# A decoder kernel on eight cores: summing the scan's states by transposes that add up in PSUM, and weights stored by partition

## The chip, the cores and the metric

The kernel runs on all eight NeuronCores of one Trainium2 chip, as one program. Each core computes two of the sixteen sequences; the weights are the same for all, and each core loads them for itself. The metric is the time of one execution in microseconds on the device, of the slowest core. In what follows PE is TensorE, ACT is ScalarE, DVE is VectorE, POOL is GpSimd and SP the queue from which all transfers are issued. PSUM is the memory into which PE writes its products, in eight banks of 128 partitions times 512 fp32 numbers.

## The reference

A decoder of six steps, each followed by a layer norm over x plus the step's result: self-attention with rotary embedding and capped scores, cross-attention on a context, a mixture of experts, a selective scan, a second cross-attention with normed queries and keys, and a linear layer with ternary weights. All is fp32. A core's x is 2 x 128 x 512. The change's main part is in the fourth step:

```python
delta = softplus(x @ W_delta_1 @ W_delta_2 + b_delta_2)      # x: conv and silu of resid_norm @ W_in, 1024 channels
Bm = x @ W_B                                                 # 16 states
Cm = x @ W_C
A = -exp(A_log)

def step(h, inp):                                            # over the 128 tokens
    d_l, B_l, C_l, x_l = inp
    A_bar = exp(d_l[:, :, None] * A)
    h = h * A_bar + (d_l * x_l)[:, :, None] * B_l[:, None, :]
    y_l = einsum('ben,bn->be', h, C_l)                       # the sum over the 16 states
    return (h, y_l)

y_skip = (y + x * W_D) * silu(resid_norm @ W_skip)
return resid + y_skip @ W_out
```

## The kernel before

**Stages.** Each step is a stage (`stage_self_attention` L160, `stage_cross_attention` L527, `stage_experts` L999, `stage_selective_scan` L1375, `stage_normed_attention` L1990, which also does the last layer). `program` (L2547) lays out one on-chip arena, issues the first loads (`load_start`, L2636), and gives each engine its part of each stage in turn. The order on every engine is written out by hand: an engine's queue is strictly in order, and a semaphore wait holds everything behind it. A `reused` call (L54) is such a wait, for a buffer to come free.

**Units of the scan.** Channels lie on partitions, 128 of the 1024 at a time: 8 tiles for each of 2 sequences, 16 units, numbered i = 0 to 15 (`FINAL` is 15). A unit's state is 128 partitions x 16 states x 128 tokens; three such buffers go round (`STATES`). For unit i:
- POOL multiplies delta times x with B into the state buffer (`make_inputs`, L1976), once unit i-2 is weighed and `y_summed` says that the sum of unit i-3 is done with that buffer.
- ACT computes the decays exp(delta A) in four pieces of four states into three PSUM banks that go round (`decays`, L1725; a piece waits for the DVE scan that frees its bank).
- DVE runs four scans of 4 x 128 numbers each (`scan`, L1865), multiplies all with C (`weigh`, L1873), and before that gates the sum of unit i-2 (`gate_y`, L1884).
- PE adds x times W_D, a product with a diagonal matrix (`skip_term`, L1581), and then the 16 states, each by a product with the identity as stationary operand and the state as the moving one, all into one quarter bank `ps[:, Y_BANK[i % 2], 0:TOK]` (`sum_states`, L1590). An fp32 product shows as two MATMUL instructions. A transpose (`turn`, L109, recorded at L112) shows as one.

**What stands between.** In PE's loop, ahead of the sum of unit i, stand output products of earlier units (`OUT_AT`, `project_out`, L1601, from unit 5 on) and key/value projections of the next stage (`KV_AT`, `project_kv`, recorded at L105: two at i = 1, 4 and 7, one at most others). All projections share one bank, so each waits until ACT has copied the one before (`copy_kv`, L1733). In ACT's loop for i stand: pieces 0 to 2 of the decays of unit i+1; at i = 0 and 1 some tanh, at i = 2 the copies of B, C and the low projection of the second sequence (L1699, L1694), at i = 3 its softplus between two table loads (L80); the copies of that unit's projections; piece 3 of unit i+1. The last unit is weighed and summed in quarters.

**Start.** PE waits for the identity, multiplies it with itself (`keep_clock`, L302), turns x, goes on, and then projects q, k and v (`proj`, L231), with a wait for the load of each group of columns. The weights are loaded from their usual row order (`chunks`, L2558): a tile of 128 partitions gets one run of a row for each of its k slices. The small parameters of the scan come in eight loads, the tables for the rotary embedding in three.

## Time and profile before

| | |
|---|---|
| median of 3 runs | 540.91 us (540.73 to 562.81) |
| the profiled execution, its own time | 537.71 us |
| its span, slowest core (core 6); all cores | 535.6 us; 526.9 to 535.6 |
| mean granted PE clock of core 6 | 0.963 |
| PE, DVE, ACT, POOL busy, share of the span | 94%, 66%, 46%, 26% |
| 512 MATMULs of the state sums (L1590) | 63.1 us busy |
| 292 MATMULs of the transposes (L112) | 43.5 us busy |
| 64 scans (L1865), 15 weighings (L1873) on DVE | 73.7 and 34.6 us busy |
| 256 decays (L1725) on ACT | 75.7 us busy |
| DMA packets; of these under 512 B | 20328; 5083 |

Shares are of the whole span, over stages with different limits. MATMULs overlap, so that one lasts longer than the distance to the next; a row of the timeline that merges n instructions gives the time from the first start to the last end. PEclk is the granted clock, where 1.00 is 2.4 GHz and 0.50 is 1.2 GHz. An idle time in brackets ends with what released the instruction.

### The profile page before, as it was taken

What the parts mean: (1) busy time and instruction counts of PE and PEld (TensorE: products, weight loads), DVE (VectorE), ACT (ScalarE), POOL (GpSimd) and SP (SyncE); (2) the same over time, 40 slices, a digit from 0 to 9 for tenths busy, and PEclk for the clock granted to TensorE, in tenths of its full rate; (3) what the DMA queues carried; (4) which work ended last, traced back from release to release, by engine and by line L of the source; (5) the groups of instructions that cost most, each with busy time, mean ns of one, the idle gap of its engine ahead of it and who ended that gap; (6) DMA issues with size and microseconds to landing.
All of it is one profiled execution on the core that took longest, in us unless ns stands there. A gap on an engine that the chain in (4) does not pass through costs nothing.

```text
span 535.6 us, 6839 instructions; the slowest of 8 cores (526.9 to 535.6 us)
## 1 busy us (share of the span) xinstructions
PE 501.4 (94%) x2384; PEld 318.8 (60%) x2384; DVE 351.9 (66%) x600; ACT 248.7 (46%) x860; POOL 140.2 (26%) x89
## 2 busy tenths in 40 slices
PE   8999999989999999999999979899998897999994
PEld 6546666955553334444489867577775744565751
DVE  0522549056355999999766998889999665533633
ACT  0231525234115565750259759576866712731600
POOL 0241422010000000000103355456655046373401
PEclk9999999589889999999999999799998998999999
DMA  8987112000002899910218104007000406400000
GB/s 222 334 249 268 49 54 111 1 0 1 1 0 79 276 311 291 337 51 0 86 75 258 59 1 158 0 1 223 14 2 0 158 0 196 140 1 0 0 15 26
DMA packets 20328, 54.20 MB, mean 101 GB/s; under 512 B 5083, under 2 KB 6843, under 8 KB 16707
## 3 DMA queue, kind: packets, MB, share of 16 engines
q1 hardware_dynamic: 20294, 53.76, 30.9%
q8 instruction: 19, 0.31, 0.2%
q14 instruction: 15, 0.12, 0.1%
HBM read 53.18 MB, written 0.58 MB: 100 GB/s over the span
## 4 chain that ended last, share of the span: by engine, by line
PE 45%; DVE 34%; issue 14%; POOL 3%; ACT 3%; POOLq 1%; DMA 0%; DVEq 0%
PE banks L105 7%; DVE arena L1865 7%; PE banks L1590 6%; PE banks L231 5%; PE banks L1128 4%; PE banks L2159 4%; DVE arena L1873 3%; PE banks L112 3%; DVE arena L1825 2%; DVE arena L1338 2%; DVE arena L1288 2%; PE banks L1601 1%; PE banks L2117 1%; PE banks L302 1%; DVE arena L1270 1%
## 5 line engine op out<-in xcount | busy, mean ns | idle before, releaser
L105 PE MATMUL banks<-arena 128*128 128x512 f32 (+1 forms) x528 | 154.5, 447 | 11.3 <-issue 3.9
L105 PEld LDWEIGHTS banks<-arena 128*128 128x128 f32 x528 | 80.5, 193 | 75.9 <-issue 72.8
L1976 POOL TENSOR_TENSOR arena<-arena 128x2048 f32<-128x2048 f32 x15 | 68.1, 4543 | 68.9 <-DVE arena L1873 50.2
L1865 DVE TENSOR_TENSOR_SCAN arena<-banks,arena 128x512 f32<-128x512 f32 x64 | 73.7, 1202 | 9.4 <-ACT banks L1725 9.4
L1725 ACT ACTIVATE banks<-arena 128x127 f32<-128x127 f32 x256 | 75.7, 355 | 7.2 <-DVE arena L1865 7.2
L1590 PE MATMUL banks<-arena 128*128 128x128 f32 x512 | 63.1, 283 | 2.6 <-DVE arena L1873 2.6
L1590 PEld LDWEIGHTS banks<-arena 128*128 128x128 f32 x512 | 61.5, 199 | 4.1 <-DVE arena L1873 3.1
L157 POOL TENSOR_TENSOR arena<-arena 128x1 f32<-128x1 f32 x12 | 6.6, 552 | 217.0 <-DVE arena L139 217.0
L1128 PE MATMUL banks<-arena 128*128 128x512 f32 x128 | 60.8, 618 | 0.7 <-ACT arena L1170 0.7
L112 PE MATMUL banks<-arena 128*128 128x128 f32 x292 | 43.5, 289 | 3.3 <-DVE arena L2409 0.8
L112 PEld LDWEIGHTS banks<-arena 128*128 128x128 f32 x292 | 35.8, 152 | 15.5 <-issue 9.0
L1220 ACT ACTIVATE arena<-arena 128x128 f32<-128x128 f32 x112 | 32.9, 295 | 17.3 <-DVE arena L1304 10.4
L1128 PEld LDWEIGHTS banks<-arena 128*128 128x128 f32 x128 | 23.7, 194 | 28.1 <-issue 26.8
L1873 DVE TENSOR_TENSOR arena<-arena 128x2048 f32<-128x2048 f32 x15 | 34.6, 2305 | 0.0
L2159 PE MATMUL banks<-arena 128*128 128x512 f32 x64 | 28.1, 592 | 0.0
L231 PE MATMUL banks<-arena 128*128 128x512 f32 x64 | 28.1, 594 | 0.0
L719 PEld LDWEIGHTS banks<-arena 128*128 128x128 f32 x128 | 20.5, 245 | 1.4 <-ACT arena L826 1.4
L719 PE MATMUL banks<-arena 128*128 128x17 f32 x128 | 20.2, 296 | 0.9 <-ACT arena L826 0.9
L1220 ACT ACTIVATION_READ_ACCUMULATOR arena<-arena 128x1 f32 x112 | 20.9, 187 | 0.0
L826 ACT ACTIVATE arena<-banks 128x512 f32<-128x512 f32 x16 | 9.5, 594 | 24.3 <-PE banks L112 24.3
L231 PEld LDWEIGHTS banks<-arena 128*128 128x128 f32 x64 | 11.9, 190 | 14.2 <-issue 14.2
L2159 PEld LDWEIGHTS banks<-arena 128*128 128x128 f32 x64 | 11.9, 190 | 13.4 <-issue 13.4
(203 smaller groups left out, 687.9 us busy)
## 6 DMA issues: line engine op xcount, KB each, us to landing
arena<-in_L_ffn_router_w SPq DMA_DIRECT2D x8, 1024.0 KB, 5.9
arena<-in_L_ffn_expert_w SPq DMA_DIRECT2D x8, 1024.0 KB, 14.6
arena<-in_L_xattn_Wq SPq DMA_DIRECT2D x5, 1024.0 KB, 10.7
arena<-b_and_c SPq DMA_DIRECT2D x4, 1024.0 KB, 5.5
arena<-in_L_xattn_Wo SPq DMA_DIRECT2D x16, 256.0 KB, 6.3
arena<-in_L_attn_Wo SPq DMA_DIRECT2D x1, 2048.0 KB, 15.7
arena<-in_L_attn_W_in SPq DMA_DIRECT2D x1, 2048.0 KB, 11.7
arena<-in_L_attn_W_skip SPq DMA_DIRECT2D x1, 2048.0 KB, 17.4
```

The source lines that it names most:

```text
L105: last = pe.matmul(bank, stationary(c), moving(c), start=(c == 0), stop=(c == chunks - 1))
L112: last = pe.transpose(bank[:, i * P:(i + 1) * P], tile, ident)
L231: last = pe.matmul(ps[:, P_BANK[c], :], xT[:, k, :], Wqkv[:, k, c * D:(c + 1) * D], start=(k == 0), stop=(k == KC - 1))
L719: done = pe.matmul(ps[:, Y_BANK[half], h * 17:(h + 1) * 17], probT[:, n % 4, g * P:(g + 1) * P], V[:, 16 * half + h, :], start=True, stop= ...
L1128: pe.matmul(bank, xT[b][:, k, :], panel(2 * p + half)[:, k, :], start=(k == 0), stop=False)
L1220: last = act.activation(tile[n % 2][:, e, :], tile[n % 2][:, e, :], ACT.Copy, accum_out=part[b][:, e, 2 * p + kind:2 * p + kind + 1])
L1590: last = pe.matmul(ps[:, Y_BANK[i % 2], 0:TOK], ident, state[i % STATES][:, n, :], start=False, stop=(n == N - 1))
L1725: last = act.activation(ring(q)[:, n, 1:], dl[g][:, u, 1:], ACT.Exp, scale=A[:, u, k:k + 1])
L1865: dve.tensor_tensor_scan(flat, ring(q).rearrange("p n t -> p (n t)"), flat, 0.0, ALU.mult, ALU.add).then_inc(scanned, 1)
L1873: dve.tensor_tensor(state[i % STATES], state[i % STATES], Cb[g], ALU.mult).then_inc(weighed, 1)
L1976: pool.tensor_tensor(state[i % STATES], spread(dx[:, u, :], 1, N), Bb[g], ALU.mult).then_inc(inputs_ready, 1)
L2159: last = pe.matmul(ps[:, O_BANK, :], yT[:, h, :], Wo[h], start=(h == 0), stop=(h == H - 1))
```

## The change

For all units but the last, `sum_states` and `skip_term` are replaced. `sum_transposed` makes each state the stationary operand and the identity the moving one, in transpose mode, 16 into the same place: this leaves the sum turned, tokens on partitions. ACT copies it to the arena (`copy_sum`, at the end of its loop for i, behind piece 3 of the decays of i+1). `turn_back(i)` then does the skip term and one plain product of that copy with the identity into the second quarter of the bank, and signals `y_summed`. It stands in PE's loop for unit i+1, behind the output and key/value products of that unit and ahead of its sum. The last unit keeps the old way of summing. Two semaphores and two buffers are new.

The other part: nearly all weights are rearranged on the host so that each partition's share is one run in memory, and q's columns come in two blocks; W_B and W_C are one load, the scan's parameters and gq and gk one load, cosines, sines and causal mask one load; the waits count accordingly. What is loaded, and when in the order, stays.

```diff
@@ -1401,6 +1401,7 @@
     xr = r1.take(D)
     stats, moments, rstd = r1.take(6), r1.take(3), r1.take(1)
     xstats, xmoments, xrms = r1.take(6), r1.take(3), r1.take(1)
+    summed = [r1.take(P) for _ in range(2)]
     Cb = [r2.take(N, TOK)]
 
     xp.append(Region(arena, r2.at).take(JT, TOK + TAPS - 1))
...
@@ -1572,22 +1575,37 @@
                 if j % HALF == HALF - 1:
                     last.then_inc(delta_projected, 1)
 
-        def skip_term(g, u):
-            i = g * UNITS + u
+        def sum_transposed(i):
 
             if i < 2:
                 pe.wait_ge(skip_gated, i + 1)
+            pe.wait_ge(weighed, i + 1)
             reused(pe, gated, i - 1)
-            pe.matmul(ps[:, Y_BANK[i % 2], 0:TOK], w_d[:, u, :], xs[g][:, u, :], start=True, stop=False)
-
-        def sum_states(g, u, sums=range(N)):
-            i = g * UNITS + u
+            for n in range(N):
+                last = pe.matmul(ps[:, Y_BANK[i % 2], 0:TOK], state[i % STATES][:, n, :], ident, start=(n == 0),
+                                 stop=(n == N - 1), is_transpose=True)
+            last.then_inc(states_summed, 1)
+
+        def turn_back(i):
+
+            g, u = i // UNITS, i % UNITS
+            pe.wait_ge(sum_copied, i + 1)
+            pe.matmul(ps[:, Y_BANK[i % 2], TOK:2 * TOK], w_d[:, u, :], xs[g][:, u, :], start=True, stop=False)
+            pe.matmul(ps[:, Y_BANK[i % 2], TOK:2 * TOK], summed[i % 2], ident, start=False, stop=True)\
+                .then_inc(y_summed, 1)
+
+        def skip_term_last():
+            i = FINAL
+            reused(pe, gated, i - 1)
+            pe.matmul(ps[:, Y_BANK[i % 2], TOK:2 * TOK], w_d[:, UNITS - 1, :], xs[LAST][:, UNITS - 1, :], start=True,
+                      stop=False)
+
+        def sum_last(sums):
+            i = FINAL
             for n in sums:
-                if i < FINAL and n == 0:
-                    pe.wait_ge(weighed, i + 1)
-                if i == FINAL and n % PN == 0:
+                if n % PN == 0:
                     pe.wait_ge(weighed, i + n // PN + 1)
-                last = pe.matmul(ps[:, Y_BANK[i % 2], 0:TOK], ident, state[i % STATES][:, n, :], start=False,
+                last = pe.matmul(ps[:, Y_BANK[i % 2], TOK:2 * TOK], ident, state[i % STATES][:, n, :], start=False,
                                  stop=(n == N - 1))
             if n == N - 1:
                 last.then_inc(y_summed, 1)
...
@@ -1641,16 +1659,18 @@
                 project_out(m)
             for m in KV_AT.get(i, ()):
                 project_kv(m)
-            skip_term(g, u)
-            sum_states(g, u)
+            if i:
+                turn_back(i - 1)
+            sum_transposed(i)
         for m in OUT_AT[FINAL]:
             project_out(m)
-        skip_term(LAST, UNITS - 1)
-        sum_states(LAST, UNITS - 1, range(2 * PN))
+        turn_back(FINAL - 1)
+        skip_term_last()
+        sum_last(range(2 * PN))
         project_out(FINAL - 2)
-        sum_states(LAST, UNITS - 1, range(2 * PN, 3 * PN))
+        sum_last(range(2 * PN, 3 * PN))
         project_out(FINAL - 1)
-        sum_states(LAST, UNITS - 1, range(3 * PN, N))
+        sum_last(range(3 * PN, N))
         start_next(pe)
         project_out(FINAL)
 
...
@@ -1725,6 +1745,12 @@
                     last = act.activation(ring(q)[:, n, 1:], dl[g][:, u, 1:], ACT.Exp, scale=A[:, u, k:k + 1])
                 last.then_inc(decays_ready, 1)
 
+        def copy_sum(i):
+
+            act.wait_ge(states_summed, i + 1)
+            reused(act, y_summed, i - 1)
+            act.activation(summed[i % 2], ps[:, Y_BANK[i % 2], 0:TOK], ACT.Copy).then_inc(sum_copied, 1)
+
         def copy_kv(m):
             act.wait_ge(kv_projected, m + 1)
             if m == 3 * KV_FIRST:
...
@@ -1776,6 +1802,7 @@
                 double_resid(0)
             if i < FINAL:
                 decays((i + 1) // UNITS, (i + 1) % UNITS, range(3, PIECES))
+                copy_sum(i)
         double_resid(LAST)
 
         act.wait_ge(inputs_ready, SEQS * UNITS)
...
@@ -1881,7 +1908,7 @@
         def gate_y(i):
             g, u = i // UNITS, i % UNITS
             dve.wait_ge(y_summed, i + 1)
-            dve.tensor_tensor(sk[g][:, u, :], ps[:, Y_BANK[i % 2], 0:TOK], sk[g][:, u, :], ALU.mult)\
+            dve.tensor_tensor(sk[g][:, u, :], ps[:, Y_BANK[i % 2], TOK:2 * TOK], sk[g][:, u, :], ALU.mult)\
                 .then_inc(gated, 1)
 
         def normalise(b):
...
@@ -2637,26 +2668,25 @@
 
             sp.dma_start(const["ident"], t["ident"]).then_inc(const["ident_loaded"], DMA)
             sp.dma_start(h[0][0], row(x, 0)).then_inc(x_loaded[0], DMA)
-            for i, (rows, cols) in enumerate(((slice(0, 2), slice(0, D)), (slice(2, 4), slice(0, D)),
-                                              (slice(0, KC), slice(D, 2 * D)))):
-                sp.dma_start(Wqkv[:, rows, cols], chunks(t["L0_attn_Wq"])[:, rows, cols]).then_inc(q_loaded[i], DMA)
+            for i, (c, rows) in enumerate(((0, slice(0, 2)), (0, slice(2, KC)), (1, slice(0, KC)))):
+                at = c * KC * D
+                sp.dma_start(flat(Wqkv[:, c, rows, :]),
+                             t["L0_attn_Wq"][:, at + rows.start * D:at + rows.stop * D]).then_inc(q_loaded[i], DMA)
             sp.dma_start(const["freq"], t["freq"].partition_broadcast(P)).then_inc(pos_loaded, DMA)
             sp.dma_start(const["pos"].rearrange("t (b p) -> t b p", p=2), pos.rearrange("b t p -> t b p"))\
                 .then_inc(pos_loaded, DMA)
-            for name in ("rope_cos", "rope_sgnsin", "causal"):
-                sp.dma_start(const[name], t[name]).then_inc(const["rope_loaded"], DMA)
+            sp.dma_start(rope_tables, t["rope_tables"]).then_inc(const["rope_loaded"], DMA)
             for i, name in enumerate("kv"):
-                sp.dma_start(Wqkv[:, :, (2 + i) * D:(3 + i) * D], chunks(t[f"L0_attn_W{name}"]))\
+                sp.dma_start(flat(Wqkv[:, 2 + i, :, :]), t[f"L0_attn_W{name}"])\
                     .then_inc(kv_loaded[i], DMA)
             sp.dma_start(h[0][1], row(x, 1)).then_inc(x_loaded[1], DMA)
-            sp.dma_start(Wo, chunks(t["L0_attn_Wo"])).then_inc(a_out_loaded, DMA)
+            sp.dma_start(flat(Wo), t["L0_attn_Wo"]).then_inc(a_out_loaded, DMA)
             for b in range(SEQS):
                 sp.dma_start(ca[b], row(ctx, b)).then_inc(ctx_loaded, DMA)
             for tile, name in ((xWq, "L0_xattn_Wq"), (xWkv, "L0_xattn_Wkv"), (xWout, "L0_xattn_Wout")):
-                sp.dma_start(tile, chunks(t[name])).then_inc(b_loaded, DMA)
+                sp.dma_start(flat(tile), t[name]).then_inc(b_loaded, DMA)
             sp.dma_start(bout, t["L0_xattn_bout"].partition_broadcast(P)).then_inc(b_loaded, DMA)
-            for name, tile in (*scan_params.items(), *((n, const[n]) for n in ("gq", "gk"))):
-                sp.dma_start(tile, t[name]).then_inc(const["params_loaded"], DMA)
+            sp.dma_start(params, t["scan_params"]).then_inc(const["params_loaded"], DMA)
 
         def load_panels(sp, a):
 
...
@@ -2676,9 +2706,8 @@
 
         def load_scan(sp):
 
-            for tile, name in ((W_in, "W_in"), (W_skip, "W_skip"), (Wd1, "W_delta_1"), (Wbc[:, :, 0:16], "W_B"),
-                               (Wbc[:, :, 16:32], "W_C"), (W_out, "W_out")):
-                sp.dma_start(tile, chunks(t[f"L1_attn_{name}"])).then_inc(d_loaded, DMA)
+            for tile, name in ((W_in, "W_in"), (W_skip, "W_skip"), (Wd1, "W_delta_1"), (Wbc, "W_BC"), (W_out, "W_out")):
+                sp.dma_start(flat(tile), t[f"L1_attn_{name}"]).then_inc(d_loaded, DMA)
             sp.dma_start(Wd2, t["L1_attn_W_delta_2"]).then_inc(d_loaded, DMA)
 
         def load_keys(sp):
...
@@ -2819,7 +2846,16 @@
     given = {"x": inputs["x"], "ctx": inputs["ctx_1024"], "pos": inputs["fside_BxSx2_0"]}
     given.update({name: inputs[name] for name in _WEIGHTS})
     wq = _np.asarray(given["L0_attn_Wq"])
-    given["L0_attn_Wq"] = wq.reshape(D, 4, 2, 2, 64).transpose(0, 1, 3, 2, 4).reshape(D, 1024)
+    wq = wq.reshape(D, 4, 2, 2, 64).transpose(0, 1, 3, 2, 4).reshape(D, 1024)
+
+    def by_partition(w):
+        w = _np.asarray(w)
+        return w.reshape(-1, P, w.shape[1]).swapaxes(0, 1).reshape(P, -1)
+    given["L0_attn_Wq"] = _np.concatenate([by_partition(wq[:, 0:D]), by_partition(wq[:, D:2 * D])], axis=1)
+    given["L1_attn_W_BC"] = by_partition(_np.concatenate([given.pop("L1_attn_W_B"), given.pop("L1_attn_W_C")], axis=1))
+    for name in ("L0_attn_Wk", "L0_attn_Wv", "L0_attn_Wo", "L0_xattn_Wq", "L0_xattn_Wkv", "L0_xattn_Wout",
+                 "L1_attn_W_in", "L1_attn_W_skip", "L1_attn_W_delta_1", "L1_attn_W_out"):
+        given[name] = by_partition(given[name])
 
 
     router = _np.asarray(given["L0_ffn_router_w"]).reshape(KC, P, 2, 4, KC, P).transpose(0, 2, 5, 4, 3, 1)
```

## Rows read from the trace of the kernel before

**Rows 1.** The page, part 4: the chain's shares of the span.

```profile
PE 45%; DVE 34%; issue 14%; POOL 3%; ACT 3%; POOLq 1%; DMA 0%; DVEq 0%
```

**Rows 2.** Timeline, a unit of the scan: start, us, engine, line, operation, tiles, count.

```profile
377.36 4.55 DVE L1865 TENSOR_TENSOR_SCAN arena<-banks,arena 128x512 f32<-128x512 f32 x4
...
377.99 3.74 PE L1590 MATMUL banks<-arena 128*128 128x128 f32 x32
...
384.22 2.33 DVE L1865 TENSOR_TENSOR_SCAN arena<-banks,arena 128x512 f32<-128x512 f32 x2
```

**Rows 3.** The chain in order of time, 315 to 370: start, us, what.

```profile
320.68 3.57 PE banks L1590 x32
...
340.92 4.54 PE banks L1590 x32
...
356.12 0.22 PE banks L1581 x2
356.35 3.57 PE banks L1590 x32
359.92 0.86 PE banks L1601 x2
360.78 1.72 PE banks L105 x4
```

**Rows 4.** Timeline, PE around its pauses; in brackets idle before and what ended it.

```profile
301.92 3.74 PE L1590 MATMUL banks<-arena 128*128 128x128 f32 x32
...
309.93 1.96 PE L105 MATMUL banks<-arena 128*128 128x512 f32 x4 [2.56 <-ACT arena L1733]
...
336.74 3.75 PE L105 MATMUL banks<-arena 128*128 128x512 f32 x4 [3.18 <-issue]
...
407.08 5.47 PE L1590 MATMUL banks<-arena 128*128 128x128 f32 x32 [2.11 <-DVE arena L1873]
```

**Rows 5.** Timeline of DVE, the scans that waited for ScalarE after 320.

```profile
332.66 1.22 DVE L1865 TENSOR_TENSOR_SCAN arena<-banks,arena 128x512 f32<-128x512 f32 x1 [2.25 <-ACT banks L1725]
...
342.29 1.22 DVE L1865 TENSOR_TENSOR_SCAN arena<-banks,arena 128x512 f32<-128x512 f32 x1 [2.66 <-ACT banks L1725]
...
350.69 1.22 DVE L1865 TENSOR_TENSOR_SCAN arena<-banks,arena 128x512 f32<-128x512 f32 x1 [1.44 <-ACT banks L1725]
...
366.98 1.23 DVE L1865 TENSOR_TENSOR_SCAN arena<-banks,arena 128x512 f32<-128x512 f32 x1 [1.01 <-ACT banks L1725]
```

**Rows 6.** Timeline of DVE, the last gate of the scan stage.

```profile
425.32 0.29 DVE L1884 TENSOR_TENSOR arena<-banks,arena 128x128 f32<-128x128 f32 x1 [3.44 <-PE banks L1590]
```

**Rows 7.** Timeline of PE, a run of transposes in the fifth stage.

```profile
449.74 3.66 PE L112 MATMUL banks<-arena 128*128 128x128 f32 x32
```

**Rows 8.** Timeline of ScalarE in the scan stage.

```profile
312.42 4.73 ACT L1725 ACTIVATE banks<-arena 128x127 f32<-128x127 f32 x16
...
320.50 0.28 ACT L1694 ACTIVATE arena<-banks 128x128 f32<-128x128 f32 x1 [2.14 <-PE banks L1558]
...
326.13 1.28 ACT L80 ACT_TABLE_LOAD   x1
```

**Rows 9.** Windows: us, busy us of PE, PEld, DVE, ACT, POOL, PEclk, DMA, GB/s.

```profile
95.00:107.00 12.00, 12.00 (x60) 12.00 (x60) 0.68 (x2) 2.39 (x4) 0.08 (x1) 0.50 0.00 1
...
336.00:340.00 4.00, 3.26 (x4) 1.51 (x5) 3.63 (x4) 0.64 (x2) 3.65 (x1) 0.50 0.00 0
...
449.00:453.50 4.50, 4.40 (x35) 3.63 (x33) 2.32 (x4) 2.57 (x4) 2.20 (x1) 1.00 0.98 342
...
493.00:497.00 4.00, 3.44 (x30) 2.99 (x28) 3.89 (x10) 2.55 (x5) 1.49 (x2) 1.00 0.00 0
```

**Rows 10.** Timeline, the start: Wq's three loads and the first projections.

```profile
1.64 1.45 SPq L2642 DMA_DIRECT2D arena<-in_L_attn_Wq  x3
...
10.81 13.90 PE L231 MATMUL banks<-arena 128*128 128x512 f32 x32
```

**Rows 11.** DMA issues by line: Wq's third load, KB and us to landing.

```profile
arena<-in_L_attn_Wq SPq DMA_DIRECT2D x1, 1024.0 KB, 10.7
```

More of the change, by code:

```diff
@@ L230, in proj @@
             for k in chunks:
-                last = pe.matmul(ps[:, P_BANK[c], :], xT[:, k, :], Wqkv[:, k, c * D:(c + 1) * D],
+                last = pe.matmul(ps[:, P_BANK[c], :], xT[:, k, :], Wqkv[:, c, k, :],
                                  start=(k == 0), stop=(k == KC - 1))
@@ L471, in vector @@
         follower.start["table"](dve, 0)
-        dve.wait_ge(const["rope_loaded"], 3 * DMA)
+        dve.wait_ge(const["rope_loaded"], DMA)
         for c in range(3):
@@ L503, in mask @@
             mask_with(pool, g, masked)
-        pool.wait_ge(const["rope_loaded"], 3 * DMA)
+        pool.wait_ge(const["rope_loaded"], DMA)
         for c in range(3):
@@ L1453, in stage_selective_scan @@
     y_summed = sem("d_y_summed")
+    states_summed = sem("d_states_summed")
+    sum_copied = sem("d_sum_copied")
     gated = sem("d_gated")
@@ L1614, in project_kv @@
                     lambda k: kv_weights[kind][k][:, c * D:(c + 1) * D], 2).then_inc(kv_projected, 1)
-        pe.wait_ge(weights_loaded, 7 * DMA)
+        pe.wait_ge(weights_loaded, 6 * DMA)
         turn_x(0)
@@ L1733, in copy_kv @@
             act.activation(kv_homes[KV_HOMES[m // KV_FIRST]][:, m % KV_FIRST, :], ps[:, KV_BANK, :], ACT.Copy).then_inc(kv_copied, 1)
-        act.wait_ge(const["params_loaded"], 8 * DMA)
+        act.wait_ge(const["params_loaded"], DMA)
         act.activation(A, A, ACT.Exp).then_inc(params_set, 1)
@@ L1807, in start_vector @@
         x_moments(dve, 0)
-        dve.wait_ge(const["params_loaded"], 8 * DMA)
+        dve.wait_ge(const["params_loaded"], DMA)
         dve.tensor_scalar(conv_pair, conv_pair, 0.5, None, ALU.mult).then_inc(params_set, 1)
@@ L2555, in program, with flat @@
         ps = stack.enter_context(nc.psum_tensor("banks", [P, 8, 512], F32))
-        def chunks(w):
-            return w.rearrange("(k p) n -> p k n", p=P)
+        def flat(tile):
+            return tile.rearrange("p k n -> p (k n)")
         CONST = 193 * KB
@@ L2564, in program @@
             ("ident", P), ("minus_half", 1), ("freq", 4), ("pos", 2 * SEQS), ("rope_cos", 64), ("rope_sgnsin", 64),
-            ("causal", P), ("gq", 1), ("gk", 1))}
+            ("causal", P))}
+        rope_tables = arena[:, c.at - P - 128:c.at]
         const["cT"] = [c.take(2, P) for _ in range(SEQS)]
@@ L2569, in program @@
         conv_pair = arena[:, c.at:c.at + JT * (taps + 1)]
+        params_at = c.at
         scan_params = {"conv_w": c.take(JT, taps), "conv_b": c.take(JT), "b_delta": c.take(JT),
                        "A_log": c.take(JT, 16), "W_D": c.take(JT), "norm_w": c.take(KC)}
+        const["gq"], const["gk"] = c.take(1), c.take(1)
+        params = arena[:, params_at:c.at]
         scan_bc = c.take(TOK)[0:32, :]
@@ L2579, in program @@
         w = Region(arena, 0, 48 * KB)
-        Wqkv, Wo = w.take(KC, 4 * D), w.take(8, D)
+        Wqkv, Wo = w.take(4, KC, D), w.take(8, D)
         q_loaded, kv_loaded = ([sem(f"a_{n}{i}_loaded") for i in range(count)] for n, count in (("q", 3), ("kv", 2)))
@@ L2699, in load_last_weight @@
         def load_last_weight(sp):
-            sp.dma_start(W, chunks(t["L1_ffn_weight"])).then_inc(f_weight, DMA)
+            sp.dma_start(flat(W), t["L1_ffn_weight"]).then_inc(f_weight, DMA)
         def load_outs(sp, d, fbias):
@@ L2806, in tables @@
         "ident": np.eye(P, dtype=np.float32),
-        "rope_cos": np.concatenate([cos, cos], -1).astype(np.float32),
-        "rope_sgnsin": np.concatenate([-sin, sin], -1).astype(np.float32),
-        "causal": (k <= q).astype(np.float32),
+        "rope_tables": np.concatenate([cos, cos, -sin, sin, (k <= q)], -1).astype(np.float32),
     }
@@ L2832, in by_tile @@
         return _np.asarray(inputs[name]).reshape(8, P, *rest).swapaxes(0, 1)
-    given["conv_w"] = _np.asarray(inputs["L1_attn_conv_w"]).reshape(4, 8, P).transpose(2, 1, 0)
-    given["conv_b"], given["b_delta"] = by_tile("L1_attn_conv_b"), by_tile("L1_attn_b_delta_2")
-    given["A_log"], given["W_D"] = by_tile("L1_attn_A_log", 16), by_tile("L1_attn_W_D")
-    given["norm_w"] = _np.asarray(inputs["L1_attn_norm_w"]).reshape(KC, P).T
-    given["gq"], given["gk"] = (_np.asarray(inputs[f"L1_xattn_{n}"]).reshape(P, 1) for n in ("gq", "gk"))
-    given["L1_ffn_weight"] = _np.asarray(inputs["L1_ffn_weight"]).T
+    params = (_np.asarray(inputs["L1_attn_conv_w"]).reshape(4, 8, P).transpose(2, 1, 0), by_tile("L1_attn_conv_b"),
+              by_tile("L1_attn_b_delta_2"), by_tile("L1_attn_A_log", 16), by_tile("L1_attn_W_D"),
+              _np.asarray(inputs["L1_attn_norm_w"]).reshape(KC, P).T,
+              *(_np.asarray(inputs[f"L1_xattn_{n}"]).reshape(P, 1) for n in ("gq", "gk")))
+    given["scan_params"] = _np.concatenate([a.reshape(P, -1) for a in params], axis=1)
+    given["L1_ffn_weight"] = by_partition(_np.asarray(inputs["L1_ffn_weight"]).T)
     given.update(tables())
```

## The prediction

> **What bounds the kernel now.** I read the chain of waits first, then the DVE and PE timelines of the scan stage, then the idle times and what ended them. By the chain the whole span is 45% PE and 34% DVE [rows 1], but shares hide the stage: its 16 units (a unit is one of 8 channel tiles of one of 2 sequences) run from 290.84 to 425 us. A unit costs DVE four scan pieces, a gate and a weighing, 6.86 us from scan to scan: 377.36 to 384.22 [rows 2]. PE's unit is the skip term, the sum, two matmuls of the output and four of a key/value projection: 0.22 + 3.57 + 0.86 + 1.72 = 6.37 us [rows 3]. So the two engines are nearly even, and both are nearly full.
>
> The chain in order of time shows who leads. From 320.68 to 365 us it runs through PE, with five state sums on it, the first at 320.68 and the last at 356.35 [rows 3]; from 366 to 407 through DVE; from the sum at 407.08 [rows 4] to the end through PE again. The price of the PE parts is DVE's idle time: DVE waits four times for ScalarE's decays, 2.25 us before 332.66, 2.66 before 342.29, 1.44 before 350.69 and 1.01 before 366.98 [rows 5], the last three because ScalarE stood in its queue behind the copy of a projection that PE had not finished, the first because of a chain of projections and a table load; and 3.44 us at the very end for PE's last sum [rows 6]. So 7.36 + 3.44 = 10.8 us is all that a cheaper PE could give back, however much PE work goes; for the rest DVE's own work sets the time.
>
> **The sum itself.** Now each of the 15 sums before the last is 32 instructions in 3.74 us [rows 2]. After, it is 16 transposes. The nearest row is 32 transposes of 32 different tiles in 3.66 us [rows 7]: pitch (3.66 - 0.27) / 31 = 0.109 us, so 16 take 16 x 0.109 = 1.75 us in the queue, 1.9 to the result. The turn back is an fp32 matmul beside the skip term, two more instructions, 0.22 us. PE saves 3.57 - 1.75 - 0.22 = 1.6 us a unit, 24 us in all, mostly off the path. What no row shows is a transpose that adds to what is there; bounds: 0.109 us, or the two instructions of a normal product, 3.74 us a sum and no gain. I take 0.109, since the products of the sum before also add into one place and run at (3.74 - 0.27) / 31 = 0.112 an instruction.
>
> **ScalarE's copy** is 128x128 out of PSUM, 0.28 us [rows 8], 15 times. Its time is small; its place is not. ScalarE's queue for unit i is: decays of i+1, pieces 0 to 2; the copies of projections; piece 3; and now the copy of sum i, which waits for PE. Behind it stand the decays of i+2 (and at units 2 and 3 the copies that feed the second sequence's delta). Where DVE leads that is free: with the scan of unit i starting at 0, weighing ends at 6.9, the sum at 8.8; piece 3 of i+1 can only follow DVE's first scan of i+1 and ends at 9.2, so the copy goes at 9.2 to 9.5; the next decays could start at 9.2 and are wanted at 13.7. The turn back stands on PE behind output and key/value work of the next unit, at 6.9 + 1.75 + 0.86 + 1.72 + 0.45 = 11.7, and DVE gates that unit at 18.2. GpSimd's input maker of unit i+2 waits for the turn back of unit i-1 and for the weighing of unit i, which is later. No cost in units 9 to 14.
>
> **Where PE's pause is longer, its clock is the cost.** Rows: after a pause of 3.18 us four matmuls took 3.75 us in place of 1.88, at a granted clock of 0.50, 1.2 GHz, and a pause of 2.11 us before 407.08 was followed by a sum of 5.47 us in place of 3.74; after 2.56 us, before 309.93, the four still took 1.96, at the full 2.4 GHz [rows 4, 9]. So I replay the stage with the half level after pauses clearly over these:
> - Units 0 to 2. The first sum starts at 301.9 [rows 4] less the skip term, and ends at 303.4, not 305.5, and the first projection at 305.1. The second waits for ScalarE's copy at 309.9, which hangs on DVE's convolution and does not move. The pause grows from 2.56 to 4.8 us: half level, the projection ends at 313.7 instead of 311.9. Its copy and piece 3 of unit 2's decays come at 315.4, where the scan wants them at 314.1: DVE +1.3.
> - Units 1 to 4. Sum 1, partly at the half level, ends near 316.7; ScalarE's copy of it holds the decays of unit 3 (317.0 to 320.5; now four pieces end at 312.42 + 4.73 = 317.15 [rows 8]), and these hold the copy of B and C (320.5 instead of 318.1), then the low projection (to 322.9), its copy, piece 3 (to 324.4), sum 2 (325.0) and its copy, the decays of unit 4 (to 328.75). The softplus table load that was at 326.13 [rows 8] starts there. DVE's scan of unit 4 ends its wait at 335.3 instead of 332.66: +2.6 in all.
> - Unit 5. Fourth and fifth projection at the half level as now; one copy more, 0.25 - 0.15: +2.7.
> - Units 6 and 8. PE is through sum 4, outputs and projection before ScalarE has done its decays; the waits of 1.44 and 1.01 go: +2.7 - 1.44 - 1.01 = +0.2. In unit 8 PE pauses 2.4 us between its two projections; half level there would cost 1.0. Taken at a half, +0.5: +0.7.
> - Units 9 to 14: 6.86 us each on DVE, as before. PE is busy 1.75 + 0.45 + 0.86 + 1.72 = 4.8 of it.
> - Tail. DVE's last weighing ends at 421.88. Now PE ends at 425.3, because the slow sum at 407.08 made it late. After, the sum before last is over by 416.3, and behind the last weighing stand one quarter of the sum (0.9) and what is left of an output (0.2): the wait of 3.44 becomes 1.2: -2.2.
>
> Sum: +0.7 - 2.2 = -1.5 us.
>
> **Weights and constants: nothing.** Every fp32 product stays. PE runs without a pause from 2.67 through the first projections, 10.81 to 24.7 [rows 10]. Wq's third piece is issued at about 2.6 and lands 10.7 us later, at 13.3; it is wanted after eight of the 32 matmuls, at 10.81 + 8 x 0.43 = 14.2 [rows 10, 11]. The cover is PE's own work, so earlier data gives nothing; the margin is 0.9 us, and data a fifth later would cost 1 to 2 us. Nothing speaks for later: the same bytes move in longer runs and fewer requests. Wk and Wv follow in the same queue and are wanted 3.4 us apart.
>
> **Numbers.** The profiled run took 537.7 us around a span of 535.6; 537.7 - 1.5 = 536.2. The median of the runs is 540.9, 3.2 above, so 539.4.
>
> **Rivals.**
> 1. *The clock holds through units 0 to 2* (the pause is 4.8 by my count, 2.56 left it full). Then steps one and two shrink to one copy, +0.3, and the count at unit 9 is 0.6 - 2.45 = -1.85; with -2.2, -4.0: 536.9. Chance 0.20.
> 2. *Slower: PE at the half level all through units 5 to 14.* Everything then takes twice as long, as the 3.75 us for 1.88 do [rows 4]: sum 3.5, turn back and skip 0.9, output 1.7, projection 3.4, 9.5 us against DVE's 6.86, +2.6 for 10 units, +26: 565. It decides if PE's pause of 2.1 us a unit, beside transposes, is enough to lose the clock for good. For it: from 95 to 107 us PE was busy 12.00 of 12 us, with transposes and 17-column products, at 0.50 [rows 9]. Against it: 449 to 453.5 held 32 transposes and 1.00, and 493 to 497, nearly all transposes, had 1.00 too [rows 7, 9]. Once PE lags it has no pauses left, and after the 3.75 us at 336.74 the clock came back within the next sum, 4.54 us for 3.57 [rows 3]. Chance 0.08.
>    The Trainium skill (TensorE: Matmul & The Clock Gate, Part 4: PE-mode transpose) says the full clock does not engage for transpose mode, which does not count as busy in the same way. By that rule this rival would be the forecast; the rows at 449 and 493 disagree, those at 95 fit.
> 3. *The adding transposes cost like products*, so the change does not do what it is: sums as before, five turn backs of 0.22 on the chain at 320 to 365, 0.3 for each of two copies, up to 1 at the tail: +2.5, 543.4. Chance 0.07.
> 4. *The weights come late at the start*: +1 to 2 on the forecast, 541. Chance 0.05.
>
> The forecast has 0.50; the last 0.10 is couplings that I don't see, either way. 2%, about what can be told from no change, is 530.1 to 551.7. Below it lies little more than the floor of 540.9 - 10.8 = 530.1 itself: 0.04. Above it rival 2 and some of the unseen: 0.10. Within: 0.86. The range goes from 533, below rival 1, towards the floor, to 545, above rival 3, and leaves out rival 2 and some of the unseen.
>
> **What would show it.** Right: sums of 1.9 us with a pitch of 0.109; a half-clock stretch from about 309 to 315; the softplus table load near 328.7; no DVE wait for decays in units 6 and later, DVE units of 6.86 us; a last wait of about 1.2 us. Wrong: sums of 3.7 us; a PE clock of 0.50 over units 9 to 14 with DVE waiting each unit; a first projection that waits for Wq; or ScalarE's copies delaying decays in units where DVE leads.

## The result: 1.2% slower, and the profile after

The changed kernel takes 547.16 us (median of 22 runs) against 540.91 (23 runs of the kernel before). The ratio after to before is 1.0121, 95% interval 1.0088 to 1.0153, so +6.5 us where -1.5 was forecast. Some executions of either kernel run at a lower granted clock on one die (the medians hold them, the ratios leave them out), and in the profiled one of the changed kernel cores 2 and 3 did, so the profile is read from its other six cores, mostly core 5, against core 5 of the kernel before (span 532.3 us).

The view of the cores, changed kernel:

```profile
core 2: 562.1 us, clock 0.875
core 3: 564.4 us, clock 0.870
core 4: 534.3 us, clock 0.957
core 5: 543.1 us, clock 0.942
core 6: 532.8 us, clock 0.963
```

**Where the time is.** I take the scan stage from the start of its first scan to its last gate. Before, it took 130.8 to 134.5 us, depending on the core; after, 137.5 to 141.8 on the other six cores. On core 5 it went from 132.3 to 141.6 us, +9.3, the largest step of the six (+3.1 to +9.0 on the others, each against the same core before), and its span from 532.3 to 543.1. So the loss is in the stage that was to gain. What of it? Idle time first. The summed waits of core 5 from 291 to 430 us (engine, line, what it waited for: us in total, times, longest), changed kernel:

```profile
POOL arena L2003 <- PE banks L1594: 34.4, 4, 10.8
...
POOL arena L2003 <- DVE arena L1900: 23.4, 9, 4.3
...
DVE arena L1892 <- ACT banks L1745: 7.7, 6, 2.8
```

and the kernel before:

```profile
POOL arena L1976 <- DVE arena L1873: 48.1, 13, 7.1
...
DVE arena L1865 <- ACT banks L1725: 7.3, 5, 2.4
...
DVE arena L1884 <- PE banks L1590: 2.8, 1, 2.8
```

DVE's waits for decays are 7.7 and 7.3 us, but 0.5 and 1.4 of these lie ahead of the first scan, so inside the stage as I count it they are 7.2 and 5.9; the wait for the last sum fell from 2.76 to 1.37. Together DVE waits 8.5 us in the stage, where it waited 8.7. DVE does not *wait* longer. What is new is the first line of the changed kernel: GpSimd's input maker now waits four times for PE's turn back (L1594), where before it waited for DVE's weighing alone.

**DVE's instructions themselves got longer.** The lines view, core 5, 290 to 430 us, changed kernel (busy us, mean ns of one):

```profile
L1900 DVE TENSOR_TENSOR arena<-arena 128x2048 f32<-128x2048 f32 x15 | 41.3, 2756 | 0.0
```

The same 15 weighings were 34.6 us before. The timeline shows which ones, and beside what. Core 5 of the changed kernel:

```profile
310.55 3.75 PE L105 MATMUL banks<-arena 128*128 128x512 f32 x4 [4.61 <-ACT arena L1759]
...
314.52 0.63 PE L1594 MATMUL banks<-arena 128*128 128x128 f32 x2
...
315.30 4.51 POOL L2003 TENSOR_TENSOR arena<-arena 128x2048 f32<-128x2048 f32 x1 [10.84 <-PE banks L1594]
316.09 1.22 DVE L1892 TENSOR_TENSOR_SCAN arena<-banks,arena 128x512 f32<-128x512 f32 x1 [1.27 <-ACT banks L1745]
317.23 3.73 DVE L1857 SCALAR_TENSOR_TENSOR arena<-arena 128x512 f32<-128x512 f32 x2
...
321.09 2.27 DVE L1900 TENSOR_TENSOR arena<-arena 128x2048 f32<-128x2048 f32 x1
...
328.09 4.54 POOL L2003 TENSOR_TENSOR arena<-arena 128x2048 f32<-128x2048 f32 x1 [8.28 <-PE banks L1594]
328.95 1.22 DVE L1892 TENSOR_TENSOR_SCAN arena<-banks,arena 128x512 f32<-128x512 f32 x1 [1.02 <-ACT banks L1745]
...
330.09 0.27 DVE L1911 TENSOR_TENSOR arena<-banks,arena 128x128 f32<-128x128 f32 x1
330.27 4.51 DVE L1900 TENSOR_TENSOR arena<-arena 128x2048 f32<-128x2048 f32 x1
...
373.71 4.52 POOL L2003 TENSOR_TENSOR arena<-arena 128x2048 f32<-128x2048 f32 x1 [5.71 <-PE banks L1594]
...
375.83 4.56 DVE L1900 TENSOR_TENSOR arena<-arena 128x2048 f32<-128x2048 f32 x1
```

Core 5 of the kernel before, the same place in the stage:

```profile
311.58 4.56 DVE L1865 TENSOR_TENSOR_SCAN arena<-banks,arena 128x512 f32<-128x512 f32 x4
316.06 1.36 DVE L1830 SCALAR_TENSOR_TENSOR arena<-arena 128x512 f32<-128x512 f32 x2
...
311.74 4.53 POOL L1976 TENSOR_TENSOR arena<-arena 128x2048 f32<-128x2048 f32 x1 [7.07 <-DVE arena L1873]
```

Read the two together. Before, GpSimd's product starts 0.16 us after DVE's four scans, lasts 4.53, and the scans last 4.56: they lie side by side, and neither is slower for it. There is no slack: the product ends at 316.27, 0.13 us behind the scans. After, the product starts where the turn back lets it, at 315.30. A scan that takes its decays from PSUM (`banks`) still runs beside it at 1.22 us. But the first DVE instruction with two operands in the arena, the gate of x at 317.23, takes 3.73 us for 1.36, and the weighing at 330.27 takes 4.51 for 2.27. That one ends at 334.78, and GpSimd's product ended at 332.63: 2.15 us, nearly a weighing's whole length, lie *behind* the product. So the weighing makes next to no headway beside the product: it ends as if it had started when GpSimd was done.

The Trainium skill (SBUF — State Buffer, section "SBUF: two separate sides") has this as a rule: the two engines share a pair of ports to SBUF under an exclusive lock, and of a DVE operation with two SBUF inputs and a GpSimd operation that reads SBUF, whichever starts first holds the pair for its whole instruction and the other fully blocks. This trace agrees, with 4.51 us for 2.27, and with the 0.27 us of the gate at 330.09, whose one input is in PSUM.

Four blocked places, in units 2, 3, 5 and 8: 2.37 + 2.24 + 2.30 + 2.29 = 9.2 us on core 5 (the third place, a weighing of 4.57 us, starts at 351.10), against +9.3 of the stage. The other cores agree once DVE's waits are set apart. The stage less DVE's waits in it is 123.6 to 123.7 us on all eight cores before, so that the spread of 3.7 us between cores is all waits; in the changed kernel it is 131.4 to 133.1 on the six cores, 7.7 to 9.4 us more, and their four blocked places sum to 7.6 to 9.2.

### The profile page after: what moved, and what is told of

The parts are those of the page before. It is cut to its first block, busy times and chain, and to the rows that moved or that the text cites. A ratio compares the mean times of both kernels' runs of the same rounds, so it can differ in the third digit from the quotient of the medians.

```text
span 564.4 us, 6451 instructions; the slowest of 8 cores (532.8 to 564.4 us)
## 1 busy us (share of the span) xinstructions
PE 522.2 (93%) x2174; PEld 321.0 (57%) x2174; DVE 361.4 (64%) x600; ACT 252.8 (45%) x875; POOL 140.2 (25%) x89
## 4 chain that ended last, share of the span: by engine, by line
PE 74%; DVE 16%; issue 5%; ACT 3%; POOL 2%; DMA 0%; POOLq 0%; DVEq 0%
PE banks L105 22%; PE banks L1128 11%; DVE arena L1892 7%; PE banks L231 6%; PE banks L112 6%; PE banks L2186 4%; DVE arena L1900 4%; PE banks L719 3%; PE banks L296 3%; PE banks L751 2%; PE banks L622 2%; PE banks L274 1%; PE banks L2144 1%; PE banks L674 1%; PE banks L2164 1%
## 5 line engine op out<-in xcount | busy, mean ns | idle before, releaser
L105 PE MATMUL banks<-arena 128*128 128x512 f32 (+1 forms) x528 | 166.7, 476 | 13.8 <-issue 5.1
L105 PEld LDWEIGHTS banks<-arena 128*128 128x128 f32 x528 | 87.3, 210 | 82.8 <-issue 79.7
L1128 PE MATMUL banks<-arena 128*128 128x512 f32 x128 | 63.3, 641 | 0.7 <-ACT arena L1170 0.7
L112 PE MATMUL banks<-arena 128*128 128x128 f32 x292 | 46.8, 305 | 3.2 <-ACT arena L844 1.1
L112 PEld LDWEIGHTS banks<-arena 128*128 128x128 f32 x292 | 38.4, 160 | 17.4 <-issue 10.8
L1585 PE MATMUL banks<-arena 128*128 128x128 f32 x240 | 35.9, 315 | 8.2 <-DVE arena L1900 8.1
L1128 PEld LDWEIGHTS banks<-arena 128*128 128x128 f32 x128 | 24.6, 202 | 29.1 <-issue 27.9
L1900 DVE TENSOR_TENSOR arena<-arena 128x2048 f32<-128x2048 f32 x15 | 40.8, 2720 | 0.0
L1585 PEld LDWEIGHTS banks<-arena 128*128 128x128 f32 x240 | 32.5, 162 | 10.3 <-DVE arena L1900 10.3
L231 PE MATMUL banks<-arena 128*128 128x512 f32 x64 | 33.2, 683 | 0.0
L2186 PE MATMUL banks<-arena 128*128 128x512 f32 x64 | 28.1, 592 | 0.0
L231 PEld LDWEIGHTS banks<-arena 128*128 128x128 f32 x64 | 13.6, 216 | 17.3 <-issue 17.0
L719 PEld LDWEIGHTS banks<-arena 128*128 128x128 f32 x128 | 22.2, 263 | 0.9 <-ACT arena L826 0.9
L719 PE MATMUL banks<-arena 128*128 128x17 f32 x128 | 21.9, 310 | 0.3 <-ACT arena L826 0.3
L2186 PEld LDWEIGHTS banks<-arena 128*128 128x128 f32 x64 | 11.9, 190 | 13.4 <-issue 13.4
```

What stands on the lines that cost most here:

```text
L105: last = pe.matmul(bank, stationary(c), moving(c), start=(c == 0), stop=(c == chunks - 1))
L112: last = pe.transpose(bank[:, i * P:(i + 1) * P], tile, ident)
L231: last = pe.matmul(ps[:, P_BANK[c], :], xT[:, k, :], Wqkv[:, c, k, :], start=(k == 0), stop=(k == KC - 1))
L719: done = pe.matmul(ps[:, Y_BANK[half], h * 17:(h + 1) * 17], probT[:, n % 4, g * P:(g + 1) * P], V[:, 16 * half + h, :], start=True, stop= ...
L1128: pe.matmul(bank, xT[b][:, k, :], panel(2 * p + half)[:, k, :], start=(k == 0), stop=False)
L1585: last = pe.matmul(ps[:, Y_BANK[i % 2], 0:TOK], state[i % STATES][:, n, :], ident, start=(n == 0), stop=(n == N - 1), is_transpose=True)
```

## The experiments

Theory: **the loss is GpSimd's late start.** `make_inputs(i+2)` waits for `y_summed` of unit i-1, which now comes with the turn back, behind a whole unit's projections. Rivals: the half-clock stretches after PE's longer pauses; ScalarE's copy in its queue; the new weight layout. All ratios are to the kernel before, on the same chip, with the 95% interval; "stage" is first scan to last gate on each core, 130.8 to 134.5 us before.

**1. The two parts of the change alone.** `weights_only`: the kernel before with the new layout, nothing of the scan changed. `scan_only`: the transposed sum with the old layout.

```diff
 # weights_only, its first line; the others are the layout part of the change
-    ... Wqkv[:, k, c * D:(c + 1) * D],
+    ... Wqkv[:, c, k, :],
```

> The kernel before, with nothing changed but how the weights and constants lie in memory and are loaded. Theory A (all of the loss is in the scan stage): the same time as before, ratio 1.000 +- 0.003, first scan and scan stage of 131 to 134.5 us as before. Rival B (the new layout costs at the start or lands late somewhere): 2 us or more slower, and a wait of TensorE for a load.

Measured: 538.11 us, 0.9943 [0.9894, 0.9991]; stage 132.2 to 135.4. The time fits neither theory: 0.9943 lies below 1.000 +- 0.003, and the stage is not shorter, up to 0.9 us longer.

> The kernel before with the transposed sum, ScalarE's copy and the turn back, and the old layout of the weights. Theory A: the whole effect, scan stage 137 to 142 us, ratio 1.010 to 1.015. Rival B: no more than half of it, below 1.006.

Measured: 545.16 us, 1.0075 [1.0026, 1.0124]; stage 135.5 to 141.6, the 15 weighings 41.3 us on core 5. The stage is nearly that of theory A, the ratio lies between the two theories. The loss of the stage belongs to the sum, not to the layout; of the time, the sum alone shows +0.75% in place of +1.2%, with intervals that overlap.

**2. GpSimd earlier.** A state buffer is free once it has been summed; the turn back reads the copy, not the states. So the input maker may wait for the transposed sum instead:

```diff
-            reused(pool, y_summed, i - STATES + 1)
+            reused(pool, states_summed, i - STATES + 1)
```

> The changed kernel, but GpSimd's input maker waits for the end of the transposes of the unit that used its state buffer, not for its turn back. Theory A (GpSimd, started late by the turn back, reads the arena while VectorE wants to weigh, and VectorE waits until it is done): no weighing above 2.7 us, the scan stage 5 to 6 us shorter than in the changed kernel on every core, about 133 to 136 us, and the time 4 to 6 us below the changed kernel's, close to before. Rival B (the stage is long because TensorE's clock falls in its pauses, and the long weighings only fill a wait that is there anyway): the stage shorter by less than 2 us.

Measured: 535.12 us, 0.9936 [0.9917, 0.9956]; stage 132.1 to 133.5, weighings 34.6 us again, and the stage less DVE's waits 123.5 to 123.7, as in the kernel before. One line turns +1.2% into -0.6%, some 10 us, where theory A had 4 to 6; the stage fell by 4 to 10. The timeline of core 4:

```profile
310.30 3.75 PE L105 MATMUL banks<-arena 128*128 128x512 f32 x4 [4.61 <-ACT arena L1759]
311.13 3.44 DVE L1892 TENSOR_TENSOR_SCAN arena<-banks,arena 128x512 f32<-128x512 f32 x3
311.29 4.51 POOL L2003 TENSOR_TENSOR arena<-arena 128x2048 f32<-128x2048 f32 x1 [7.06 <-DVE arena L1900]
...
315.85 1.22 DVE L1892 TENSOR_TENSOR_SCAN arena<-banks,arena 128x512 f32<-128x512 f32 x1 [1.27 <-ACT banks L1745]
...
316.99 1.27 DVE L1857 SCALAR_TENSOR_TENSOR arena<-arena 128x512 f32<-128x512 f32 x2
...
326.43 2.28 DVE L1900 TENSOR_TENSOR arena<-arena 128x2048 f32<-128x2048 f32 x1
```

The product starts with the scans again, its releaser is DVE's weighing, and the gate of x is back from 3.73 to 1.27 us, the weighing from 4.51 to 2.28. The pause of 4.61, the four matmuls in 3.75 and the wait of 1.27 are still there: they are another cost, which experiment 4 takes up.

The same with the old layout (`scan_only` and that one line):

> The transposed sum with the early GpSimd, but the old layout of the weights. Theory A (the layout of the weights is worth nothing): the same as the early GpSimd with the new layout, ratio to before 0.992 to 0.996. Rival B (the layout gives 3 us, as the run with the weights alone had it, 0.9943): ratio 0.998 to 1.001, and the start of the scan stage later.

Measured: 536.43 us, 0.9955 [0.9932, 0.9979]; stage 132.1 to 133.5. The late start is what both layouts lose by.

**3. The late start by itself, in the kernel before.** If the mechanism is right it must cost the old kernel as much, with its sum, clock and layout untouched. From unit 9 on the input maker also waits for the second scan of the unit that stands on DVE:

```diff
             reused(pool, y_summed, i - STATES + 1)
+            if 9 <= i < SEQS * UNITS:
+                pool.wait_ge(scanned, (i - 1) * PIECES + 2)
```

> The kernel before, with its old sum, in which GpSimd's input makers of units 9 to 15 wait in addition for two scan pieces of the unit before, so that they run from 2.3 to 6.9 us of a unit, over the time at which VectorE wants to weigh (4.7). Theory A (a weighing cannot run beside a GpSimd product): weighings of 4.4 us in these units, which end 2.2 after GpSimd does, units of 9.0 us in place of 6.9, plus 13 to 16 us in all. Rival B (they run side by side, and the long weighings of the changed kernel have another cause): weighings of 2.3 us, and only the wait for inputs, under 1 us a unit.

Measured: 554.58 us, 1.0276 [1.0228, 1.0325]; stage 144.9 to 148.8; the weighings sum to 48.7 us on core 5, +14.1. Units that took 6.9 us take 9.1. The timeline of core 5, two units:

```profile
370.82 4.55 DVE L1865 TENSOR_TENSOR_SCAN arena<-banks,arena 128x512 f32<-128x512 f32 x4
...
373.32 4.53 POOL L1978 TENSOR_TENSOR arena<-arena 128x2048 f32<-128x2048 f32 x1 [4.56 <-DVE arena L1865]
...
375.48 4.51 DVE L1873 TENSOR_TENSOR arena<-arena 128x2048 f32<-128x2048 f32 x1
...
379.92 4.55 DVE L1865 TENSOR_TENSOR_SCAN arena<-banks,arena 128x512 f32<-128x512 f32 x4
```

The product starts 2.50 us behind the scans in place of 0.16, ends at 377.85, and the weighing ends at 379.99, again 2.14 behind it. The four scans are 4.55 us, unharmed. GpSimd was not the busier for it, it was only out of step.

The runs also tell blocking from a mere sharing of speed, for the products meet the weighings at different points. One pair from this run (core 5), and one from `warm2` of the next experiment (core 5):

```profile
364.22 4.53 POOL L1978 TENSOR_TENSOR arena<-arena 128x2048 f32<-128x2048 f32 x1 [5.37 <-DVE arena L1865]
...
367.51 3.39 DVE L1873 TENSOR_TENSOR arena<-arena 128x2048 f32<-128x2048 f32 x1
```

```profile
314.58 4.54 POOL L2009 TENSOR_TENSOR arena<-arena 128x2048 f32<-128x2048 f32 x1 [5.63 <-PE banks L1594]
...
318.28 2.99 DVE L1906 TENSOR_TENSOR arena<-arena 128x2048 f32<-128x2048 f32 x1
```

With 1.24, 0.84 and, above, 2.36 us of the product left, the weighing takes 3.39, 2.99 and 4.51 us. Each time that is what is left plus 2.15; at half speed beside the product it would be half of what is left plus 2.28, so 2.7 us for the second.

**4. The clock.** Products of the identity with itself, which nobody reads, fill PE's pauses ahead of the second, fifth and ninth projection; two waits keep them in those pauses. In the changed kernel:

```diff
+            if m == 1:
+                pe.wait_ge(skip_gated, 2)
+            if m == 4:
+                pe.wait_ge(delta_ready, SEQS * 2)
+            for _ in range({1: 16, 4: 12, 8: 8}.get(m, 0)):
+                pe.matmul(ps[:, Y_BANK[1] if m == 1 else O_BANK[1], 0:TOK], ident, ident, start=True, stop=True)
             if m:
                 pe.wait_ge(kv_copied, m)
```

> The changed kernel with products of the identity with itself, which nobody reads, put on TensorE where it waits for ScalarE's copy of a projection: 16 ahead of the second projection, 12 ahead of the fifth, 8 ahead of the ninth. Theory A (the half clock delays the turn backs and by them GpSimd, so it is behind part of the loss): PEclk 1.00 from 303 to 330 us, unit 2's scan waits for no decays, the stage 2 to 5 us shorter than the changed kernel's 137.5 to 141.8, but weighings of 4.5 us remain. Rival B (the clock is off the path): under 1 us shorter.

Measured: 537.72 us, 0.9989 [0.9958, 1.0020]; stage 133.2 to 135.4. The weighings beside GpSimd's product are still there, 3.0 to 4.4, 4.15 and 3.6 us long, 38.4 to 39.9 in sum. So the clock has a share in the loss: with the pauses filled, and GpSimd still waiting for the turn back, +1.2% becomes -0.1%. The two causes are tied: with the clock held the turn back comes sooner, so the product starts sooner too (core 5, unit 2: 1.67 us behind the scans, in place of 3.92), and both costs shrink at once. With GpSimd early as well they can be told apart:

> The same idle products, and GpSimd waits for the transposes alone. Theory A (the two causes add up to all of it): the unit of 10.6 us falls to the 9.4 of before, the stage to 129 to 131 us, the time 2 to 3 us below the kernel with the early GpSimd alone, ratio to before 0.985 to 0.992. Rival B (ScalarE's copies in its queue cost the 1.2 us): the unit stays at 10.6.

Measured: 531.74 us, 0.9863 [0.9820, 0.9905], the fastest version: 1.4% under the kernel before. Stage 129.2 to 129.3 on every core. Core 3, where the pause was (L1632 is the filling):

```profile
305.54 3.73 PE L1632 MATMUL banks<-arena 128*128 128x128 f32 x32
...
310.20 1.98 PE L105 MATMUL banks<-arena 128*128 128x512 f32 x4 [0.93 <-ACT arena L1765]
311.12 4.56 DVE L1898 TENSOR_TENSOR_SCAN arena<-banks,arena 128x512 f32<-128x512 f32 x4
```

The four matmuls take 1.98 us for 3.75, and DVE's four scans run as one row without the wait of 1.27. From scan to scan unit 2 is 9.36 us again, as in the kernel before, where `pool_early` has 10.64. Against `pool_early` that is 3 to 4 us of the stage. Not every pause was filled: the fourth projection, behind one of 2.84 us, still took 3.21. And the windows (us, busy us of PE, PEld, DVE, ACT, POOL, PEclk, DMA share, GB/s), 345 to 395 us; `pool_early_warm`, core 3:

```profile
345.00:395.00 50.00, 40.48 (x211) 27.19 (x209) 50.00 (x45) 40.82 (x134) 31.73 (x7) 1.00 0.16 64
```

and the changed kernel, core 5:

```profile
309.00:316.00 7.00, 5.45 (x13) 3.42 (x14) 5.82 (x5) 2.78 (x7) 0.70 (x1) 0.53 0.00 0
345.00:395.00 50.00, 40.34 (x180) 26.24 (x179) 46.98 (x38) 34.11 (x111) 27.95 (x7) 0.91 0.17 64
```

So the full clock, 2.4 GHz, holds through seven units of transposed sums, at 1.00; what lost it were the pauses. DVE is busy 50.00 of 50 us there.

The four versions of the changed kernel side by side, as ratios to the kernel before:

| | GpSimd waits for the turn back | GpSimd waits for the sum |
|---|---|---|
| pauses empty | 1.0121 | 0.9936 |
| pauses filled | 0.9989 | 0.9863 |

The late start costs 1.9% with the pauses empty and 1.3% with them filled; the pauses cost 1.3% with GpSimd late and 0.7% with it early. Either cure alone takes the loss away, for filling the pauses also shortens the late start; but only the early GpSimd takes the blocking out.

How much of this could the kernel before have had? The same filling in it (9 and 12 products, ahead of the second and fifth projection):

> The kernel before, with its old sum, and idle products on TensorE in its two pauses: 9 ahead of the second projection, 12 ahead of the fifth. It tells what the clock alone gives without the transposed sum. Theory A (the old sum keeps TensorE late in units 4 to 8 and at the end even at the full clock): the stage 130.8 on every core, the value that cores of the kernel before had when their clock held, ratio 0.993 to 1.000, 1 to 1.5% above the transposed sum with the same idle products and the early GpSimd. Rival B (the transposed sum is worth nothing once the clock holds): 129.3, ratio 0.986.

Measured: 536.37 us, 0.9941 [0.9905, 0.9976]; stage 130.8 to 131.5. Theory A had 130.8 on every core; three have it, and on the five with 131.4 to 131.5 the granted clock of 395 to 425 us is 0.94, behind a pause of PE late in the stage that is not filled (core 5: 2.11 us ahead of the sum at 405.27, which takes 5.45 us). Where its clock holds, the old sum ends 1.5 us later than the transposed one does (129.3), elsewhere 2.2. That is what the transposed sum itself is worth in the stage, once nothing else goes wrong. The times differ by more, 0.9941 to 0.9863; but `before_warm` has the old layout of the weights too, and no run says how the rest is shared.

**5. ScalarE's copy.** In `pool_early_warm`, the copy of sum i-1 moves from the end of one loop to the middle of the next, behind pieces 0 and 1 of the decays, where it no longer waits for PE (on core 3 five copies waited, 0.46 to 0.76 us each; now none does):

```diff
-                decays((i + 1) // UNITS, (i + 1) % UNITS, range(3))
+                decays((i + 1) // UNITS, (i + 1) % UNITS, range(2))
+                if i:
+                    copy_sum(i - 1)
+                decays((i + 1) // UNITS, (i + 1) % UNITS, range(2, 3))
+            else:
+                copy_sum(i - 1)
...
                 decays((i + 1) // UNITS, (i + 1) % UNITS, range(3, PIECES))
-                copy_sum(i)
```

> The transposed sum with the early GpSimd and the idle products, and ScalarE's copy of a sum moved behind two more pieces of decays, of the unit after. Theory A (the copies wait 0.5 us for TensorE in units 1 to 4 and cost about 0.2 of their own; moved, they cost less): 0.3 to 0.8 us shorter, stage 128.5 to 129. Rival B (they are free where they stand, or the turn back now comes late): the same 129.3, or longer.

Measured: 531.85 us, 0.9873 [0.9813, 0.9934]; stage 129.0 to 129.2. Some 0.2 us of the stage and nothing in the time, less than the 0.3 to 0.8 of theory A: where the copy stands costs next to nothing.

## Why the prediction was wrong

**The step that failed** is in the part on ScalarE's copy: "GpSimd's input maker of unit i+2 waits for the turn back of unit i-1 and for the weighing of unit i, which is later. No cost in units 9 to 14." For the units named there that holds: in 9 to 14 a unit is 6.9 us on core 5, as before. But the comparison was made only there, where DVE leads. In units 2, 3, 5 and 8 PE is late, and the turn back is the later of the two. The prediction's own figures had it for unit 2: it put the end of the slow projection at 313.7 us, the turn back of unit 0 stands behind that on PE, and the weighing of unit 1 ends just ahead of the scans of unit 2, which start at 310.8 on the core that it read. Measured on core 5: weighing of unit 1 over at 311.46, turn back at 314.52, product at 315.30 [the trace above]. And a late product was given no price at all. The row that holds the price, GpSimd's 4.53 us beside the four scans' 4.56 in the kernel before, is not in the sum; it shows that any later start spills on to what follows the scans, a gate of x or a weighing. The term that was put at nothing is 9.2 us on core 5.

A second thing is missing in the same step. The half clock after the longer pause was priced by the decays that DVE waits for, and that price was right; but it also holds up the turn back (3.75 us for 1.88 ahead of it), and by that it makes the late start longer. That is why filling the pauses alone took the changed kernel from 1.0121 to 0.9989.

**The rest of the sum**, set against `pool_early`, which is the change without that step (core 4; starts within 0.4 us of the profiled core's):
- The transposed sum: 16 in 1.91 us, forecast 1.9, so pitch 0.109 in the adding form as well. Skip term and turn back 0.22 us apart, as two more products. The copy 0.28 us.
- Units 0 to 2: a pause of 4.61 us (4.8), four matmuls in 3.75, DVE's wait 1.27 (1.3).
- Units 1 to 4: the waits 1.27 and 3.62, less the 2.25 of before [rows 5], make +2.64 (+2.6); the first table load came at 329.15 (328.7).
- Unit 5: a wait of 2.54 for 2.66 [rows 5] makes +2.5 (+2.7). Units 6 and 8: the waits of 1.44 and 1.01 are gone, one of 0.73 came: +0.8 (+0.7). That wait of 0.73 stands in unit 8, where "no DVE wait for decays in units 6 and later" was to be the sign; half of it, +0.5, was in the sum.
- Tail: 1.37 in place of 3.44 [rows 6], -2.1 (-2.2).

+0.8 - 2.1 = -1.3, against the -1.5 forecast; from the kernel before to `pool_early` the stage went from 134.5 on the profiled core to 133.2. That gain is against a core on which the old kernel was slow: other cores of it had 130.8, and none of `pool_early` is under 132.1. By its time `pool_early` is 3.5 us faster (2.4 to 4.5), so some 2 us more than its stage shows; no run says where they are. So the terms hold on the profiled core; the other cores were not forecast.

**Weights: nothing**, held where it can be read, and is open as a whole. On core 5 PE's q products now run without waiting for data, but k, next in the queue, comes no sooner there. Core 5, changed kernel and, below it, the kernel before:

```profile
9.46 7.03 PE L231 MATMUL banks<-arena 128*128 128x512 f32 x16
17.88 7.13 PE L231 MATMUL banks<-arena 128*128 128x512 f32 x16 [1.38 <-DMA arena<-in_L_attn_Wk]
```

```profile
13.72 3.70 PE L231 MATMUL banks<-arena 128*128 128x512 f32 x8 [0.41 <-DMA arena<-in_L_attn_Wq]
17.78 3.70 PE L231 MATMUL banks<-arena 128*128 128x512 f32 x8 [0.36 <-DMA arena<-in_L_attn_Wk]
```

(Core 5 of `weights_only` has no wait among its first 32 products, from 11.03 to 24.93, as the core that the prediction read had none before.) The DMA packets fell from 20328 to 10951. `weights_only` has 0.9943, which would be a gain of 3 us, and with GpSimd early the new layout is the better one too, 0.9936 to 0.9955; with GpSimd late it is the worse, 1.0121 to 1.0075. The intervals of each of these two pairs overlap and their signs differ. So a gain of some 0.6%, as `weights_only` has it, may be there, but it is not shown beside the sum, and no run shows what it would come from.

**The rivals.** The clock did fall after the longer pause, so rival 1 is out. Rival 2, the half level for good, fell: 0.91 over 345 to 395 us in the changed kernel, and 1.00 with the pauses filled. The Trainium skill (TensorE: Matmul & The Clock Gate, Part 4: PE-mode transpose) says that the full clock does not engage for transpose mode; these rows disagree for fp32 transposes between other products. Rival 3 fell with the 1.91 us, rival 4 with the 17.88. What made the kernel slower, beyond the range of 533 to 545, was none of them; it was in the 0.10 for couplings not seen.

## What to carry to other kernels

When a change moves the moment at which a buffer comes free, follow it to every engine that waits for the buffer, in the units where each engine leads and not only in the steady ones, and release it at the last *read* (here the transposed sum) rather than at the step that used to coincide with it. In these traces a GpSimd product beside DVE is free under DVE instructions that have an operand in PSUM and stops those with both in the arena: look at which ones it lies under now, how much slack there is (here none), and price a shift at the whole overlap. And if a cheaper step only makes an engine pause longer, look at what its clock does after the pause before counting the saving.

## What the runs showed of the hardware

- A weighing of 2.28 us that starts beside a running GpSimd product ends 2.15 us behind it: with 0.84, 1.24 and 2.36 us of the product left it takes 2.99, 3.39 and 4.51. A scan or gate with one operand in PSUM beside such a product keeps its 1.22 and 0.27 us.
- Transposes that add into one place in PSUM have the pitch of ordinary ones, 16 in 1.91 us, and beside fp32 products the granted clock stays at 1.00 through seven units of them.
- Products that nobody reads, 32 instructions of 128 columns in a pause of 4.6 us, kept the granted clock at its full level for the projection behind it (1.98 us for 3.75); with those ahead of the fifth and ninth they were worth 3 to 4 us of a stage of 133. With GpSimd early they also made the eight cores alike, 129.2 to 129.3 us, where the stage before varied by 3.7.
- The eight cores of one execution differ in this stage only by how long DVE waits: less its waits it is 123.6 to 123.7 us on each core before.
